# A GNN's node stage between layers 2 and 3: the inverse root of the layer norm moved to GpSimd, and chunks replaced by one pipeline over units

### What does this kernel compute?

```python
def _layernorm(x, axis=-1, eps=1e-05):
    m = jnp.mean(x, axis=axis, keepdims=True)
    v = jnp.var(x, axis=axis, keepdims=True)
    return (x - m) / jnp.sqrt(v + eps)

# layer 2 (graph convolution)
    msgs = h[src] * norm[:, None]
    out = segment_sum(msgs, dst, num_segments=n) + b
    return gelu(out)

x = _layernorm(x + layer2(x))
# layer 3 begins with edge_inputs @ We1, where
#   edge_inputs = concatenate([hidden[src], hidden[dst], edge_weight])
# so each node's row is multiplied once by the two halves of We1
```

### Which lines change?

GpSimd now computes the inverse root for each unit: it adds epsilon to the variance, reads its bits as an integer, forms a first guess from `SEED - bits / 2`, and refines it in three Newton steps, `y = y * (1.5 - 0.5 * v * y * y)`; then it forms minus mean times root. Nearly every instruction is followed by a drain. ScalarE's square root and VectorE's reciprocal are gone, and with them the chunks: all engines run one loop over units, in which the second half of a unit (normalise, turn, tables) follows the first by three to four turns of the loop. 

```diff
@@ -42,6 +42,7 @@
 QB, BASE, REL = 64, 32, 0
 DRANKS = NP + 2 * P
 BIG = 1.0e30
+SEED = 1597463007.0
 RING = 8
 W0, W1, XR = F + 1, H * DH + H + 1, F + 8
 GX = 18
@@ -1880,13 +1881,14 @@
         own = [s(f"own{i}", U4) for i in range(3)]
         z, xT, ta, tb = ([s(f"{x}{i}", U4) for i in range(2)] for x in ("z", "xT", "ta", "tb"))
         st, mv = s("st", [P, 4, 6]), s("mv", [P, NT, 2])
-        dev, rs, nm = (s(x, [P, NT, 1]) for x in ("dev", "rs", "nm"))
+        rs, nm = s("rs", [P, NT, 1]), s("nm", [P, NT, 1])
+        ve, half, bits, sq = (s(x, [P, 4, 1]) for x in ("ve", "half", "bits", "sq"))
         pa, pt = [ps(f"pa{i}", U4) for i in range(2)], [ps(f"pt{i}", U4) for i in range(2)]
         pga, pgb = [ps(f"pga{i}", U4) for i in range(2)], [ps(f"pgb{i}", U4) for i in range(2)]
         s_in, come = c["s_in"], list(c["come"])
         s_o = [sem(f"s_o{i}") for i in range(2)]
-        s_A, s_z, s_zg, s_y, s_dev, s_rs, s_n, s_T, s_xT, s_G, s_ta, s_tb = (
-            sem(n) for n in ("s_A", "s_z", "s_zg", "s_y", "s_dev", "s_rs", "s_n", "s_T", "s_xT", "s_G", "s_ta", "s_tb"))
+        s_A, s_z, s_zg, s_y, s_rs, s_n, s_T, s_xT, s_G, s_ta, s_tb = (
+            sem(n) for n in ("s_A", "s_z", "s_zg", "s_y", "s_rs", "s_n", "s_T", "s_xT", "s_G", "s_ta", "s_tb"))
         block = ctx.enter_context(nc.Block())
 
         def rows_of(u):
@@ -1911,22 +1913,54 @@
                     e.dma_start(table[t * P:(t + n) * P, :].rearrange("(t p) f -> p t f", p=P), tile[u % 2][:, 0:n, :]
                                 ).then_inc(s_o[u % 2], 16)
 
-            for k, (new, old) in enumerate(flow(1)):
-                for i in range(max(len(new), len(old) + 1)):
-                    if i < len(new) and new[i] + 3 < UNITS:
-                        e.wait_ge(s_z, new[i] + 1)
-                        load(e, new[i] + 3)
-                    if 1 <= i <= len(old):
-                        store(old[i - 1])
+            for i in range(UNITS + 4):
+                if i + 3 < UNITS:
+                    e.wait_ge(s_z, i + 1)
+                    load(e, i + 3)
+                if i >= 4:
+                    store(i - 4)
             for i in range(2):
                 e.wait_ge(s_o[i], 32 * len(range(i, UNITS, 2)))
 
         @block.gpsimd
         def _(e):
-            for u in range(UNITS):
+            def clear(u):
+
                 t, n = unit(u)
                 e.wait_ge(s_A, u + 1)
                 e.memset(big[:, 1, t * P:(t + n) * P], 0.0)
+
+            def inverse(u):
+
+                t, n = unit(u)
+                y, v, h, q = rs[:, t:t + n, :], ve[:, 0:n, :], half[:, 0:n, :], sq[:, 0:n, :]
+                e.wait_ge(s_y, u + 1)
+                e.tensor_scalar(v, mv[:, t:t + n, 1:2], 1e-5, None, ALU.add)
+                e.drain()
+                e.tensor_copy(bits[:, 0:n, :], v.bitcast(I32))
+                e.tensor_scalar(h, v, -0.5, None, ALU.mult)
+                e.drain()
+                e.tensor_scalar(y.bitcast(I32), bits[:, 0:n, :], -0.5, SEED, ALU.mult, ALU.add)
+                for _ in range(3):
+                    e.drain()
+                    e.tensor_tensor(q, y, y, ALU.mult)
+                    e.drain()
+                    e.tensor_tensor(q, q, h, ALU.mult)
+                    e.drain()
+                    e.tensor_scalar(q, q, 1.5, None, ALU.add)
+                    e.drain()
+                    e.tensor_tensor(y, y, q, ALU.mult)
+                e.drain()
+                e.tensor_tensor(q, mv[:, t:t + n, 0:1], y, ALU.mult)
+                e.drain()
+                e.tensor_scalar(nm[:, t:t + n, :], q, -1.0, None, ALU.mult)
+                e.drain().then_inc(s_rs, 1)
+
+            for i in range(UNITS + 1):
+                if i < UNITS:
+                    clear(i)
+                if i >= 1:
+                    inverse(i - 1)
 
         @block.tensor
         def _(e):
@@ -1961,14 +1995,14 @@
                         last = e.matmul(o[u % 2][:, j, :], xT[u % 2][:, j, :], w["we"][:, k, :], start=True, stop=True)
                 last.then_inc(s_G, 1)
 
-            for k, (new, old) in enumerate(flow(1)):
-                for i in range(max(len(new), len(old) + 1)):
-                    if i < len(old):
-                        turn(old[i])
-                    if i < len(new):
-                        turn_acc(new[i])
-                    if 1 <= i <= len(old):
-                        table(old[i - 1])
+            turn_acc(0)
+            for i in range(UNITS + 4):
+                if i + 1 < UNITS:
+                    turn_acc(i + 1)
+                if 0 <= i - 4 < UNITS:
+                    table(i - 4)
+                if 0 <= i - 3 < UNITS:
+                    turn(i - 3)
 
         @block.scalar
         def _(e):
@@ -1978,16 +2012,10 @@
                 e.wait_ge(s_z, u + 1)
                 e.activation(z[u % 2][:, 0:n, :], z[u % 2][:, 0:n, :], ACT.Gelu).then_inc(s_zg, 1)
 
-            def deviate(chunk):
-
-                t0, t1 = span(chunk)
-                e.wait_ge(s_y, chunk[-1] + 1)
-                e.activation(dev[:, t0:t1, :], mv[:, t0:t1, 1:2], ACT.Sqrt, bias=c["eps"][:, 0:1]).then_inc(s_dev, 1)
-
-            def normal(u, k):
-
-                t, n = unit(u)
-                e.wait_ge(s_rs, k + 1)
+            def normal(u):
+
+                t, n = unit(u)
+                e.wait_ge(s_rs, u + 1)
                 for j in range(t, t + n):
                     v = big[:, 0, j * P:(j + 1) * P]
                     last = e.activation(v, v, ACT.Identity, scale=rs[:, j, :], bias=nm[:, j, :])
@@ -2009,20 +2037,15 @@
                     e.wait_ge(s_o[u % 2], 32 * (u // 2))
                 e.copy(ta[u % 2][:, 0:n, :], pga[u % 2][:, 0:n, :]).then_inc(s_ta, 1)
 
-            for k, (new, old) in enumerate(flow(1)):
-                if len(old):
-                    normal(old[0], k - 1)
-                for i in range(max(len(new), len(old) + 1)):
-                    if i < len(old):
-                        turned(old[i])
-                    if i + 1 < len(old):
-                        normal(old[i + 1], k - 1)
-                    if i < len(new):
-                        bend(new[i])
-                    if 1 <= i <= len(old):
-                        fill(old[i - 1])
-                if len(new):
-                    deviate(new)
+            for i in range(UNITS + 4):
+                if 0 <= i - 4 < UNITS:
+                    turned(i - 4)
+                if 0 <= i - 3 < UNITS:
+                    normal(i - 3)
+                if i < UNITS:
+                    bend(i)
+                if 0 <= i - 4 < UNITS:
+                    fill(i - 4)
 
         @block.vector
         def _(e):
@@ -2045,12 +2068,6 @@
                 e.drain()
                 moments(e, v, st, mv[:, t:t + n, :], n).then_inc(s_y, 1)
 
-            def scale(chunk, k):
-
-                t0, t1 = span(chunk)
-                e.wait_ge(s_dev, k + 1)
-                scalars(e, dev[:, t0:t1, :], mv[:, t0:t1, 0:1], rs[:, t0:t1, :], nm[:, t0:t1, :]).then_inc(s_rs, 1)
-
             def shift(u):
 
                 n = unit(u)[1]
@@ -2067,17 +2084,14 @@
                 e.tensor_tensor(tb[u % 2][:, 0:n, :], pgb[u % 2][:, 0:n, :], w["be"][:, :].unsqueeze(1).broadcast_to([P, n, F]),
                                 ALU.add).then_inc(s_tb, 1)
 
-            for k, (new, old) in enumerate(flow(1)):
-                if len(old):
-                    scale(old, k - 1)
-                for i in range(max(len(new), len(old)) + 1):
-                    if i < len(new):
-                        message(new[i])
-                    if 1 <= i <= len(new):
-                        settle(new[i - 1])
-                    if 1 <= i <= len(old):
-                        shift(old[i - 1])
-                        fill(old[i - 1])
+            for i in range(UNITS + 4):
+                if i < UNITS:
+                    message(i)
+                if 0 <= i - 1 < UNITS:
+                    settle(i - 1)
+                if 0 <= i - 4 < UNITS:
+                    shift(i - 4)
+                    fill(i - 4)
 
     for i in range(3):
         c["come"][i] += 16 * len(range(i, UNITS, 3))
```

### Where does the old version spend its time?

One profiled execution on the slowest core, in us unless ns is written; L12 is line 12 of the kernel. 1 busy time (PEld: TensorE's weight loads), 2 busy tenths in 40 slices (PEclk: granted clock), 3 DMA queues, 4 the chain that ended last, 5 costly groups with the idle time before them and its releaser, 6 DMA issues. The chain is left out here.

```text
span 8765.2 us, 109655 instructions
## 1 busy us (share of the span) xinstructions
PE 5078.6 (58%) x27642; PEld 4061.7 (46%) x27642; DVE 5405.3 (62%) x12914; ACT 1915.3 (22%) x6452; POOL 6185.7 (71%) x6504
## 2 busy tenths in 40 slices
PE   2555555557466666666764445555556666666665
PEld 1443344436355555555543333333345555555552
DVE  6776777678677777777642222222256777777775
ACT  1000000004355655556620000000031111111115
POOL 7777777773777777777247777777736777777774
PEclk9766766678788888888975555555567777787877
DMA  6222222223555555555332222222234444444441
GB/s 125 54 54 54 54 54 54 54 54 110 125 124 123 124 123 123 123 123 124 81 82 53 53 53 53 53 53 53 53 94 129 119 119 119 118 119 118 119 115 33
DMA packets 888888, 782.02 MB, mean 89 GB/s; under 512 B 382511, under 2 KB 746759, under 8 KB 887899
## 3 DMA queue, kind: packets, MB, share of 16 engines
q0 software_dynamic: 231344, 530.57, 24.5%
q1 hardware_dynamic: 648439, 240.37, 11.5%
q10 hardware_dynamic: 8504, 4.07, 0.2%
HBM read 713.65 MB, written 60.72 MB: 88 GB/s over the span
## 5 line engine op out<-in xcount | busy, mean ns | idle before, releaser
L844 POOL DMA_INDIRECT rows_h<-t_d,idx x1563 | 1510.4, 966 | 487.1 <-issue 465.4
L518 POOL DMA_INDIRECT rows_mlp<-t_d,idx x1563 | 1480.6, 947 | 502.8 <-issue 476.2
L518 POOL DMA_INDIRECT rows_sum<-t_d,idx x1563 | 1474.8, 944 | 506.7 <-issue 476.0
L844 POOL DMA_INDIRECT rows<-t_d,idx x1491 | 1407.6, 944 | 460.9 <-issue 452.6
L567 PE MATMUL pn_sum<-S_sum,rows_sum 128*128 128x128 f32 x3126 | 805.5, 439 | 970.9 <-DMA rows_sum<-t_d,idx 962.4
L567 PEld LDWEIGHTS pn_sum<-S_sum,rows_sum 128*128 128x128 f32 x3126 | 693.2, 326 | 1237.0 <-issue 1236.6
L686 DVE TENSOR_TENSOR big<-big,pn_sum 128x512 f32 x391 | 269.3, 689 | 1431.0 <-PE pn_sum L567 1430.4
L980 PE MATMUL pn_h<-S_h,rows_h 128*128 128x128 f32 x6252 | 1001.7, 315 | 233.4 <-ACT rows_h L882 139.6
L882 ACT ACTIVATE rows_h<-rows_h,wc_h 128x64 f32<-128x64 f32 x4688 | 1134.1, 333 | 9.8
L980 PEld LDWEIGHTS pn_h<-S_h,rows_h 128*128 128x128 f32 x6252 | 927.7, 225 | 379.3 <-issue 346.9
L980 PE MATMUL pn_h<-S_h,rows 128*128 128x128 f32 x3126 | 811.2, 385 | 454.5 <-DVE lo_h L1186 454.5
(11 more groups left out here) (336 smaller groups left out, 7876.1 us busy)
## 6 DMA issues: line engine op xcount, KB each, us to landing
dw_mlp<-bd_d SPq DMA_DIRECT2D x1563, 64.0 KB
lrb_h<-lrrow_d SPq DMA_DIRECT2D x196, 128.0 KB
lrb_mlp<-lrrow_d SPq DMA_DIRECT2D x98, 256.0 KB, 3.6
rows_h<-t_d,idx POOLq DMA_INDIRECT x1563
dw_h<-xp_d SPq DMA_DIRECT2D x1563, 3.0 KB
rows_sum<-t_d,idx POOLq DMA_INDIRECT x1563
rows_mlp<-t_d,idx POOLq DMA_INDIRECT x1563
rows<-t_d,idx POOLq DMA_INDIRECT x1491
```

The costliest lines, as they stand in the source:

```text
L518: e.indirect_dma_start(rows[:, g % NR, j, :], None, table, bass.IndirectOffsetOnAxis(ap=idx[:, b, t:t + 1].bitcast(I32), axis=0)).then_inc ...
L844: e.indirect_dma_start(rows[:, g % NR, j, :], None, table, bass.IndirectOffsetOnAxis(ap=idx[:, b16, t:t + 1].bitcast(I32), axis=0)).then_i ...
```

### What were the times without the change?

| what | value |
|---|---|
| median time | 8766.84 us |
| the profiled execution, its own time | 8767.01 us |
| its span in the trace | 8765.2 us |
| mean granted TensorE clock | 0.726 of full |
| busy over the span: TensorE, VectorE, ScalarE, GpSimd | 58%, 62%, 22%, 71% |

### What was expected?

The prediction took GpSimd at 4.9 us per unit as the changed stage's limit, slightly over VectorE's 4.21; 17 + 103 + 15 us gave 135 us against 161, 26 us less: 8741 us, range 8726 to 8773 us.

### What happened to the run time?

Slower: a run takes 0.53% more time than it did.

The kernel takes 8811.19 us (median of 8 runs, 8809.7 to 8818.23) against 8765.32 us before (8 runs): a ratio of 1.0053, with a 95% interval of 1.0042 to 1.0064. It is 46 us slower, where 26 us less was forecast.

A forecast was written before the change was run, and what follows sets the result against it.

The forecast's parts named there:

- the chunks cost time and one pipeline would win it back: In the changed stage, chunk ends and table-load gaps fill most time beyond VectorE's 105 us; 135 us against 161 without chunks.
- the gain at VectorE's pace: If the changed stage ran at VectorE's floor of 4.21 us per unit, the kernel would gain about 40 us.
- GpSimd would become the limit: In the changed stage, GpSimd's root work and clear, 4.9 us per unit, would set the pace in place of VectorE.
- by a small margin: GpSimd's 4.9 us per unit would be only a little over VectorE's 4.21 us.
- 18 x 0.24 + 0.53 = 4.9 us: GpSimd's time per unit in the changed stage: 18 added small instructions at 0.24 us plus its clear of 0.525 us.
- The 0.24 us: Estimated cost of one small GpSimd instruction with its drain, from a 98 ns clear and a 123 ns iota.
- the adverse case: GpSimd reads slowly or waits for VectorE: 0.36 us per instruction, 7.0 us per unit, 8785 us; slower had chance 0.12.
- 17 us at the start, 21 periods and 15 us at the end: Stage sum: 17 us until the fourth unit's moments, 21 GpSimd periods of 4.9 us (103 us), 15 us of tail: 135 us.

### Why was the prediction wrong?

The prediction had forecast 8741 us, 26 us faster, with a chance of 0.12 for slower. The kernel takes 8811.2 us against 8765.3 us.

- **That the chunks cost time and one pipeline would win it back: right, and worth more than forecast.** With the Newton steps left out (the root is then only a first guess), GpSimd is off the limit, the stage lasts 113.4 us in place of 161.2 us and the kernel takes 8718.9 us, 46 us less than before; the prediction had put the gain at VectorE's pace at about 40 us. VectorE's period is 4.21 us, as it was inside a chunk.
- **That GpSimd would become the limit: right. That it would be so by a small margin: wrong, and this decides the sign.** The step that failed is the price of a unit (four tiles of 128 nodes) on GpSimd, "18 x 0.24 + 0.53 = 4.9 us", an estimate for 18 small instructions and one clear. A unit takes 7.86 us on GpSimd, with no wait for another engine in it. The term was mis-sized in two parts, which a run that takes the meetings with VectorE away separates.
- **The cost of one small instruction: the larger part.** The 0.24 us came from a one-column clear of 98 ns and an iota of 123 ns, which read nothing and have no drain behind them. An instruction that reads and writes four elements takes 0.19 to 0.23 us, and with its drain 0.34 to 0.38 us from start to start. Where collisions are taken away a unit takes 6.88 us: less 0.58 us for the clear with the gap behind it, that is 0.35 us for each of 18. The surplus over 4.9 us is 2.0 us per unit, 50 us over 25 units. The drain is the smaller part of the 0.35 us: a cast of 0.19 us is followed after 0.26 us where no drain stands behind it, and another instruction of 0.19 us after 0.34 us where one does. By this pair, as an estimate, the 17 drains of a unit cost 1.4 us, and a unit without them and without collisions would still take about 5.5 us; no run took them out.
- **The meetings with VectorE: the smaller part, named only in the adverse case.** About two of GpSimd's instructions per unit, 48 in the stage, overlap one of VectorE's two additions with both operands in SBUF and last until just after its end, 0.46 to 0.77 us in place of 0.20; together they add 22.7 us. With one operand of each addition read from PSUM (the norm's bias is left out for it), the unit falls from 7.86 to 6.88 us and the kernel from 8811.2 to 8788.6 us. By the Trainium skill, page "SBUF — State Buffer", section "Who interferes with whom", a VectorE instruction with two SBUF inputs contends with a GpSimd instruction that reads SBUF, and one with a single SBUF input outside the two-port modes does not; the trace agrees: all 48 long ones overlap an addition with two SBUF inputs, and with one input of these additions in PSUM none of the 97 that overlap them is long.
- **The count of units was too small as well, which the price of 4.9 us would have hidden.** The forecast added 17 us at the start, 21 periods and 15 us at the end: 135 us. But GpSimd's roots set the pace of all 25 units: they begin 7.4 us after the stage's start and end 6.5 us before its end. At 4.9 us both ways of counting give about the same, 135 and 136 us, which is luck; at 7.86 us the forecast's way gives 197 us. The stage lasts 208.0 us, of which GpSimd's roots are 194.2 us.
- **The prediction's adverse case, in which GpSimd's small instructions cost more or wait for VectorE, had the mechanism but a size too small:** 0.36 us per instruction with its drain, and 8785 us. Averaged with the collisions it is (7.86 - 0.58) / 18 = 0.40 us. It also had TensorE stay at half clock. The granted clock was 0.63 to 0.74 of full in stretches of 40 to 46 us of the stage, against 0.61 to 0.83 before, but it did not set the pace, since GpSimd waited for no other engine after its first root. In the run without Newton steps, with the same order, it is 1.00 in the stretch where VectorE is busy throughout.

The main cause of the outcome is GpSimd's 7.3 us of small instructions per unit, nearly all with a drain behind them, where VectorE's period was 4.21 us. With the old chunks put back and only the root left on GpSimd the kernel takes 8815.1 us, as slow as the full change. With one of three Newton steps taken out it takes 8778.5 us.

### What carries over to other kernels?

When work moves to an engine that was nearly idle, price the whole chain per turn of the loop, from start to start of its instructions and with the drains, and compare it with the period of the current limit. For work of a few elements count instructions: here 18 of 0.35 us outweighed 15 us of table loads and all the gaps of the chunks. A change that couples a good schedule with a costly helper should be tried in its two halves. Here the root on GpSimd in the old schedule costs 50 us; the new schedule with a first guess in place of the root is worth 46 us less, and the three Newton steps added to it cost 92 us. Before giving GpSimd small instructions beside VectorE, look for VectorE instructions that read both operands from SBUF.

### What did the runs show of the hardware?

- A GpSimd instruction on 128 x 4 floats takes 0.19 to 0.24 us, nearly whatever the operation, and 0.18 to 0.23 us on 128 x 2, where no VectorE addition with two SBUF operands holds it. From start to start it is 0.26 us without a drain and 0.34 to 0.38 us with one in the unit shown; the former was seen on one pair of instructions only, 0.25 to 0.26 us in all 25 units.
- GpSimd's instruction is the one that waits, even where its record begins a little earlier, as in 19 of the 48 cases: one starts at 6507.55 us, VectorE's addition at 6507.59 us, and the addition keeps its 0.66 us while GpSimd's takes 0.76 us. The Trainium skill, page "SBUF — State Buffer", section "Who interferes with whom", says that the order of issue decides which of the two is blocked. The recorded starts do not show that order in these 19, and what lies between the issue, the start of a record and the first read no run here resolves.
- The collisions lock into few places of the loop. With three Newton steps 39 of 48 fall on one instruction of the step (mean 462 ns against 198 ns without collisions); with none they fall mostly on the first instruction of a root (mean 534 ns) and the last (mean 622 ns). So a mean that is large for one line need not tell of that line's operation.
